# Gathered weights by indirect transfers instead of selection products, in an AdaLN and FFN kernel

## The edit

- The weights of tiles 4 to 15 are no longer gathered by products. GpSimd issues twelve indirect transfers, one for each tile, each of 128 rows of 64 numbers from `W_rows` in memory (session rows, and one row of zeros for channels past the length) into `w_raw`; DVE works out the row numbers (`find_rows`). ScalarE makes the high parts (`spread_rows`), DVE the low parts (`spread_rows_low`).
- The index table comes in two loads, the first with what the selection of tiles 0 to 3 needs; `W_sess` is loaded ahead of the first tile of x.
- The mids of tiles 0 to 3 are copied out to `mid_first` and the broadcast term is added later at once (`add_kept`); `product_kept` comes one tile later.
- Warm-up products: 13 instead of 16 and 2 instead of 4.
- The identity in M1 is added in PSUM by DVE (`plus_one`), not by a product.
- The places of the G, weight-folding, splitting and gate steps in the tile loop are moved; the last half of the last store is issued from ScalarE's queue.

```diff
     LANG_BIAS, SCALE0, SCALE1, NEG = 5.0, 4.0, 2.0, -3.0e38
-    WARM_UP, KEEP_WARM = 16, 4
+    WARM_UP, KEEP_WARM = 13, 2
     SETS = ((0, 2), (2, 4), (4, 8), (8, 12), (12, 16))
     FOLD = D // 2
+    LATE = 4
...
         wg = sb("wg", [P, NT, 2, 2, H], f32r)
+        FROM = SETS[1][1]
+        row_f, row_ok, row_id = sb("row_f", [P, NT]), sb("row_ok", [P, NT]), sb("row_id", [P, NT], mybir.dt.uint32)
+        w_raw = sb("w_raw", [P, NT - FROM, H])
...
-        GATHER_AT = {0: 1, 2: 2, 6: 3, 8: 4}
-        G_AT = 4
-        WB_AT = {9: 0, 10: 1, 11: 2, 12: 3}
+        GATHER_AT = {0: 1}
+        ROWS_AT = {2: 2, 5: 3, 7: 4}
+        G_AT = 3
+        WB_AT = {8: 0, 9: 1, 10: 2, 11: 3}
...
-                    sp.wait_ge(out_saved, NT)
-                    sp.dma_start(out_tiles[:, t, OA:D], o_sb[:, t % 3, OA:D]).then_inc(stored[t % 3], 16)
...
-            sp.dma_start(id_b[:, :], ids).then_inc(ids_in, 16)
+            sp.dma_start(id_b[:, 0:FIRST_ID], ids[:, 0:FIRST_ID]).then_inc(ids_in, 16)
+            sp.dma_start(id_b[:, FIRST_ID:N_ID], ids[:, FIRST_ID:N_ID]).then_inc(more_in, 16)
...
             pool.wait_ge(xl_ready, 1)
-            for k in (1, 2):
-                for j in range(2):
-                    select_half(k, j)
-            for k in (3, 4):
-                for j in range(2):
-                    pool.wait_ge(y_done, 2 * (k - 2) + j)
-                    select_half(k, j)
+            for j in range(2):
+                select_half(1, j)
+            pool.wait_ge(row_ready, 1)
+            for k, (first, end) in enumerate(SETS[2:]):
+                for t in range(first, end):
+                    g.indirect_dma_start(w_raw[:, t - FROM, :], None, w_rows, bass.IndirectOffsetOnAxis(row_id[:, t:t + 1], 0)).then_inc(rows_in[k], 16)
...
-            for k in range(2):
+            for k in range(NC):
                 low_part(w_l[:, k, :], w_nat[:, k, :], w_h[:, k, :], (wh_ready, k + 1), wl_ready)
-            for k in range(2):
-                low_part(w_l[:, k + 2, :], w_nat[:, k + 2, :], w_h[:, k + 2, :], (wh_ready, k + 3), wl_ready)
-                low_part(wb_l[:, k, :], wbase[:, k, :], wb_h[:, k, :], (wbh_ready, k + 1), wbl_ready)
-            for k in range(2, NC):
+            for k in range(NC):
                 low_part(wb_l[:, k, :], wbase[:, k, :], wb_h[:, k, :], (wbh_ready, k + 1), wbl_ready)
...
+            act.dma_start(w_sess[:, :, :], w_sess_in).then_inc(sess_in, 16)
             act.dma_start(xn[:, 0, :], x_tiles[:, 0, :]).then_inc(x_in[0], 16)
-            act.dma_start(w_sess[:, :, :], w_sess_in).then_inc(sess_in, 16)
...
+            def spread_rows(k):
+
+                first, end = SETS[k]
+                act.wait_ge(rows_in[k - 2], 16 * (end - first))
+                for b in range(2):
+                    a.activation(wg[:, first:end, 0, b, :], w_raw[:, first - FROM:end - FROM, :], ACT.Copy,
+                                 scale=pair[:, b:b + 1]).then_inc(spread_ready, 1)
...
-                act.wait_ge(m1_done, d + 1)
+                act.wait_ge(m1_plus, d + 1)
...
-                if t == 0:
+                if t == 1:
...
+                if t in ROWS_AT:
+                    spread_rows(ROWS_AT[t])
...
-                if 9 <= t < 9 + NC:
-                    split_w(t - 9)
-                if 11 <= t < 11 + NC:
-                    split_wb(t - 11)
-                if t == 13:
+                if 7 <= t < 7 + NC:
+                    split_w(t - 7)
+                if 10 <= t < 10 + NC:
+                    split_wb(t - 10)
+                if t == 14:
                     tanh0(0)
...
+            last = NT - 1
+            act.wait_ge(out_saved, NT)
+            act.dma_start(out_tiles[:, last, OA:D], o_sb[:, last % 3, OA:D]).then_inc(stored_last, 16)
...
+            def find_rows():
+
+                dve.wait_ge(more_in, 16)
+                v.tensor_scalar(row_f[:, :], sess_tok, float(C), in_quad, ALU.mult, ALU.add).then_inc(row_step, 1)
+                v.tensor_scalar(row_ok[:, :], lens_tok, in_quad, None, ALU.is_gt).then_inc(row_step, 1)
+                dve.wait_ge(row_step, 2)
+                v.scalar_tensor_tensor(row_f[:, :], row_f[:, :], float(-S * C), row_ok[:, :], ALU.add, ALU.mult).then_inc(row_step, 1)
+                dve.wait_ge(row_step, 3)
+                v.tensor_scalar(row_id[:, :], row_f[:, :], float(S * C), None, ALU.add).then_inc(row_ready, 1)
+
+            def spread_rows_low(k):
+
+                first, end = SETS[k]
+                dve.wait_ge(spread_ready, 2 * k)
+                for b in range(2):
+                    v.scalar_tensor_tensor(wg[:, first:end, 1, b, :], w_raw[:, first - FROM:end - FROM, :], pair[:, b:b + 1],
+                                           wg[:, first:end, 0, b, :].bitcast(fp32), ALU.mult, ALU.subtract).then_inc(spread_low, 1)
...
-                if t == 0:
+                if t < LATE:
+                    v.tensor_copy(mid_first[:, t, :], bank_mid[:, 0:NM]).then_inc(mid_saved, 1)
+                    return
+                if t == LATE:
                     dve.wait_ge(kept_in, 16 * QB)
                 v.scalar_tensor_tensor(mid[:, t, :], mid[:, t, :], b2_col, bank_mid[:, 0:NM], ALU.mult, ALU.add).then_inc(mid_saved, 1)
+
+            def add_kept():
+
+                dve.wait_ge(kept_in, 16 * QB)
+                dve.wait_ge(mid_saved, LATE)
+                v.scalar_tensor_tensor(mid[:, 0:LATE, :], mid[:, 0:LATE, :], b2_col, mid_first[:, :, :], ALU.mult,
+                                       ALU.add).then_inc(first_saved, 1)
...
+            def plus_one(d):
+
+                dve.wait_ge(m1_done, d + 1)
+                at = slice(d * P, (d + 1) * P)
+                v.tensor_tensor(bank_m1[d % 2][:, at], bank_m1[d % 2][:, at], ident[:, :], ALU.add).then_inc(m1_plus, 1)
...
-                    dve.wait_ge(ident_ready, 1)
-                    v.tensor_copy(ident_r[:, :], ident[:, :]).then_inc(id_r_ready, 1)
...
-                if 10 <= t < 10 + NC:
-                    add_wb(t - 10)
+                if 9 <= t < 9 + NC:
+                    add_wb(t - 9)
                 if t in (10, 11):
                     rank_first(0, t - 10)
                 if t in (12, 13):
                     rank_second(0, t - 12)
-                if t == 14:
-                    gate0(0)
-                if t == 15:
+                if t - 1 in ROWS_AT:
+                    spread_rows_low(ROWS_AT[t - 1])
+                if t == 7:
+                    add_kept()
+                if t == 8:
+                    dve.wait_ge(ident_ready, 1)
                     v.tensor_copy(b0_l[K0:P, :].rearrange("p (a n) -> p a n", n=HP),
                                   ident[HP:P, 0:HP].unsqueeze(1).to_broadcast([HP, D // HP, HP])).then_inc(b0l_ready, 1)
                     dve.wait_ge(b0h_ready, 1)
                     v.scalar_tensor_tensor(b0_l[0:K0, :], b0_t[0:K0, :], SCALE0, b0_h[0:K0, :].bitcast(fp32), ALU.mult,
                                            ALU.subtract).then_inc(b0l_ready, 1)
+                if t == 15:
+                    gate0(0)
                 if t >= 1:
                     mask_y(t - 1)
                 if t >= 2:
                     save_mid(t - 2)
             gmt_low(0)
+            plus_one(0)
...
+            plus_one(1)
+            rank_second(1, 0)
...
+            plus_one(2)
...
+            plus_one(3)
...
-                    if k == 1:
-                        pe.wait_ge(spread_top, 2)
-                        pe.wait_ge(spread_bottom, 1)
-                    elif k == 3:
-                        pe.wait_ge(g_sum, 2)
-                    else:
-                        pe.wait_ge(spread_ready, 2 * (k - 1))
+                    pe.wait_ge(spread_top, 2)
+                    pe.wait_ge(spread_bottom, 1)
...
-                pe.wait_ge(spread_ready, 4)
+                pe.wait_ge(spread_ready, 2)
...
-                    pe.wait_ge(spread_ready, 2 * [first <= t < end for first, end in SETS].index(True))
+                    k = [first <= t < end for first, end in SETS].index(True)
+                    pe.wait_ge(spread_ready, 2 * k)
+                    if k >= 2:
+                        pe.wait_ge(spread_low, 2 * (k - 1))
...
-                    pe.wait_ge(spread_ready, 2 * (len(SETS) - 1))
...
-                    pe.wait_ge(id_r_ready, 1)
...
-                mm(bank_m1[d % 2][:, at], ident_r[:, :], ident_r[:, :], start=True, stop=False, skip_group_check=True)
...
-                        last = mm(bank_m1[d % 2][:, :], a[:, k, at], b[:, k, :], start=False, stop=(k == NC - 1 and part == 2),
-                                  skip_group_check=True)
+                        last = mm(bank_m1[d % 2][:, :], a[:, k, at], b[:, k, :], start=(k == 0 and part == 0),
+                                  stop=(k == NC - 1 and part == 2))
...
-                if t == 0:
+                if t == 1:
...
+    quads, quad_lens = (v.reshape(-1, 4).T.repeat(32, axis=0) for v in (ids, a["_lenS"]))
```

(57 more changed lines are left out.)

## The program it belongs to

```python
xm = x * (arange(32)[None, :] < lens_channels)[:, :, None]   # channels past the count are dropped
W, b = W_sess[ids], b_sess[ids]
h   = gelu(einsum('bct,bch->bht', xm, W) + b[:, :, None])
y0  = (einsum('bht,hs->bst', h, W2) + b2[None, :, None]) * tmask
x   = x + lora_top2_of_4(y0; A, B, Wr)
x   = x + (x @ (W with top 2 of 8 loras)) applied to (x @ (W_base + 0.5 * irfft(coefs * mask) enc) + b_base)
```

## Baseline

| | before |
|---|---|
| time, median of 3 (lowest to highest) | 162.07 us (161.38 to 165.87) |
| profiled execution: its own time | 161.49 us |
| profiled execution: span | 159.2 us |
| TensorE (PE) busy | 152.6 us, 96% |
| VectorE (DVE) busy | 113.7 us, 71% |
| ScalarE (ACT) busy | 68.3 us, 43% |
| GpSimd (POOL) busy | 48.2 us, 30% |
| granted TensorE clock | 1.00 throughout |
| share of TensorE in the chain that ended last | 85% |

### Profiler output for the unedited kernel

How to read it: one execution, slowest core, us unless ns; L and a number is a source line. 1 busy time by engine, 2 the same in 40 slices (tenths; PEclk the granted TensorE clock), 3 DMA queues, 4 the chain that set the end, 5 groups by cost and what they waited for, 6 DMA issues and landing times.

```text
span 159.2 us, 3984 instructions
## 1 busy us (share of the span) xinstructions
PE 152.6 (96%) x1566; PEld 134.8 (85%) x1566; DVE 113.7 (71%) x315; ACT 68.3 (43%) x154; POOL 48.2 (30%) x50
## 2 busy tenths in 40 slices
PE   6999899999999799999999999999999999999992
PEld 6987687787787587888998999989999989999991
DVE  0698383789999983895756786768776687765663
ACT  0589754999798444333422203221142202211120
POOL 1350432111469492333333323314332033300000
PEclk9999999999999999999999999999999999999999
DMA  4973999982201600000250111711011110111105
GB/s 140 325 234 116 274 278 391 399 347 78 70 0 25 247 0 4 0 0 0 45 222 0 68 66 33 296 70 66 13 53 70 66 54 16 66 70 66 66 0 198
DMA packets 8369, 18.03 MB, mean 113 GB/s; under 512 B 1176, under 2 KB 1952, under 8 KB 7840
## 3 DMA queue, kind: packets, MB, share of 16 engines
q1 hardware_dynamic: 7616, 16.98, 31.0%
q10 hardware_dynamic: 736, 0.81, 1.5%
HBM read 13.58 MB, written 4.21 MB: 112 GB/s over the span
## 4 chain that ended last, share of the span: by engine, by line
PE 85%; DMA 3%; DVE 3%; POOL 2%; ACT 2%; SPq 1%; issue 1%; POOLq 0%; DVEq 0%; ACTq 0%
PE bank L997 36%; PE bank L967 8%; PE bank L882 7%; PE bank L825 6%; PE bank L840 6%; PE bank L916 5%; PE bank L853 4%; PE bank L921 4%; DMA mid<-kept_rows 2%; PE bank L892 2%; PE bank L787 2%; ACT hact L373 1%; PE bank L903 1%; PE bank L808 1%; DMA kept_rows<-kept 1%; POOL gm L283 1%
## 5 line engine op out<-in xcount | busy, mean ns | idle before, releaser
L456 ACT ACTIVATE g<-top 128x1 f32<-128x1 f32 x16 | 4.7, 295 | 55.7 <-DVE top L713 55.7
L373 ACT ACTIVATE hact<-bank,h_bias 128x512 f32<-128x512 f32 x32 | 20.3, 692 | 2.5 <-PE bank L825 2.3
L997 PE MATMUL bank<-mxh,x1h 128*128 128x392 f32 (+1 forms) x64 | 20.6, 322 | 0.0
L997 PE MATMUL bank<-mxh,wb_h 128*128 128x392 f32 (+1 forms) x64 | 20.6, 322 | 0.0
L840 PEld LDWEIGHTS bank<-small,hact 128*64 128x64 f32 x512 | 16.2, 138 | 4.6 <-issue 4.0
L997 PE MATMUL bank<-mxl,x1h 128*128 128x392 f32 (+1 forms) x64 | 19.9, 311 | 0.0
L997 PE MATMUL bank<-mxl,wb_h 128*128 128x392 f32 (+1 forms) x64 | 19.9, 311 | 0.0
L997 PE MATMUL bank<-mxh,wb_l 128*128 128x392 f32 (+1 forms) x64 | 19.9, 311 | 0.0
L997 PE MATMUL bank<-mxh,x1l 128*128 128x392 f32 (+1 forms) x64 | 19.9, 311 | 0.0
L290 POOL TENSOR_TENSOR wb_l<-w_nat,wb_h 128x512 fp32r<-128x512 f32 x8 | 10.2, 1281 | 29.2 <-ACT wb_h L390 29.2
L840 PE MATMUL bank<-small,hact 128*64 128x64 f32 x512 | 18.4, 225 | 0.0
(11 more groups left out here) (133 smaller groups left out, 339.0 us busy)
## 6 DMA issues: line engine op xcount, KB each, us to landing
xn<-in_x SPq DMA_DIRECT2D x15, 256.0 KB, 4.3
out<-wbase SPq DMA_DIRECT2D x15, 256.0 KB, 2.0
xt<-in_x_t SPq DMA_DIRECT2D x2, 1024.0 KB, 6.5
w_nat<-in_x_t SPq DMA_DIRECT2D x2, 1024.0 KB, 5.0
wbase<-in_W_base SPq DMA_DIRECT2D x4, 256.0 KB, 5.6
w_nat<-in_W SPq DMA_DIRECT2D x4, 256.0 KB, 6.2
mid<-kept_rows SPq DMA_DIRECT2D x4, 136.0 KB, 3.4
xt<-in_dft SPq DMA_DIRECT2D x1, 512.0 KB, 5.1
```

The source lines that it names most:

```text
L373: a.activation(hact[:, t % 3, j, :], bank_a[t % 2][j][:, :], ACT.Gelu, bias=h_bias[:, 2 * t + j:2 * t + j + 1]).then_inc(h_ready, 1)
L997: last = mm(slots[t % 3][h][:, 0:(NX0, NX1)[h]], lhs[grp % 2][:, k, n * P:(n + 1) * P], rhs[:, k, half_x[h]], start=(k == 0 and part == 0) ...
```

## A guess before measuring

TensorE was taken to bound the kernel up to about 49 us and, alone, from 58 us on. The terms, 4.9 - 1.2 - 1.0 + 0.5 = 3.2 us net gain, gave 158.8 us, range 156.6 to 161.8.

## Timing with the edit

The kernel now needs 4.4% more time.

| | before | after |
|---|---|---|
| time, median (lowest to highest, 4 runs each) | 162.34 us (161.38 to 165.87) | 169.05 us (168.48 to 170.09) |
| ratio, 95% interval | | 1.0441 (1.0359 to 1.0523) |
| profiled execution: its own time, span | 161.49, 159.2 us | 169.27, 167.5 us |
| TensorE / VectorE / GpSimd busy | 152.6 / 113.7 / 48.2 us | 152.9 / 117.3 / 53.7 us |
| granted TensorE clock, mean | 1.00 | 0.968 |

The account below looks back on a forecast made before the run.

Parts of the forecast that it names:

- the term for VectorE: Tile loop before 49 us: six low-part subtractions, 2.1 us, and late add, 0.4, half hidden by slack; 1.2 us booked as loss.
- the first one, that TensorE bounds the kernel up to about 49 us: Start to about 49 us: TensorE bounds the kernel; 4.9 us comes off its path, though not all reaches the end.
- Off TensorE's path, 4.9 us in the first 49 us: First 49 us: fewer warm-up products, gather products and a wait of 0.71 us for a mid leave TensorE's path, 4.9 us.
- The warm-up part: Kernel start: three of sixteen warm-up products go, 1.1 us, and two of four after the first gather, 0.5 us.
- The gather products that went after tiles 6 and 8: TensorE's chain: two gathers of eight products, 1.04 us each, leave it, 2.1 us.
- The DMA term, 1 us: From 20 to 30 us, DMA full: row transfers add 0.4 MB in small pieces, 1 us booked as loss.
- The rival, twelve slow transfers on GpSimd and 164 us: Before tile 4: transfers far over 1 us each, rows near 25 us, TensorE still 5 us, 164 us; chance of slower 0.05.
- The last term, 0.5 us from the identity products and the last store: From 58 us on: removed identity products give 0.4 us, the final store issued from another engine 0.1 us.

## Afterwards

### Why the prediction was wrong

The forecast was 158.8 us (156.6 to 161.8), from 3.2 us of net gain; the change cost 6.7 us (ratio 1.0441, 1.0359 to 1.0523).

**The main cause.** The change puts two things into VectorE's step of tile 8, low parts of gathered rows and the low part of the weight b0 (earlier: tile 15), and a block of GpSimd work beside it: ScalarE's splits of the last layer's weight into high parts moved from tiles 9 to 12 to tiles 7 to 10, and GpSimd's low parts follow them. VectorE's four operations there take 6.1 us, TensorE stands still for 4.34 us (the second of two holes; the first, of 3.19 us, comes from x tile 7 landing late), and the granted clock is 0.50 (1.2 GHz) from 46 to 50 us. With b0's part alone put back at tile 15 the kernel took 164.60 us. With the splits alone put back, and b0's part left at tile 8, the four operations took 3.0 us and the kernel 164.73 us. Each takes back 4.3 to 4.5 of the 6.7 us, both together no more (164.88 us). So it is the meeting with GpSimd that costs. How the 4.3 us divide between the 3.1 us of VectorE's step and the fallen clock behind it was not tried.

**The steps of the prediction that failed** are two. The larger one is the term for VectorE. It said that VectorE's added work, 2.1 us of low parts and 0.4 us for the late add, would cost about 1.2 us. The operations were sized about right by work: one pair of low parts takes 0.88 us where GpSimd is idle, so three pairs come to 2.6 us. But the term left out that VectorE and GpSimd slow each other and that b0's part and the splits are moved into the same microseconds. The trace before already showed it: the low part of an x tile takes 0.69 us mostly and 1.14 us at 49.59 us, beside GpSimd, and b0's copy 0.98 us. Rows of the kernel before:

```profile
48.89 1.28 POOL L274 TENSOR_TENSOR select<-w_nat,select 128x512 fp32r<-128x512 f32 x1 [0.19 <-ACT select L360]
...
49.59 1.14 DVE L499 TENSOR_TENSOR xl<-xn,xh 128x512 fp32r<-128x512 f32 x1
50.13 2.97 POOL L274 TENSOR_TENSOR wb_l<-wbase,wb_h 128x512 fp32r<-128x512 f32 x2
...
50.65 0.68 DVE L515 TENSOR_TENSOR wbase<-wbase,bank 128x512 f32<-128x512 f32 x1
...
55.71 0.98 DVE L667 CAST b_l<-ident 64x512 fp32r<-64x512 f32 x1
```

The Trainium skill, page "SBUF — State Buffer", section "SBUF: two separate sides", says that the two engines share a port pair as an exclusive lock for a whole instruction, against VectorE operations in a two-port mode, and against those with two SBUF inputs where GpSimd's operation reads SBUF. The trace agrees: two low parts of rows (two SBUF inputs each) go from 0.88 to 2.93 us, while the base-weight add, which reads PSUM and one SBUF input, takes 0.68 us beside GpSimd at 50.65 us in the kernel before, as elsewhere.

The other step that failed is the first one, that TensorE bounds the kernel up to about 49 us, so that work taken off it there counts. Even with b0's low part put back at tile 15 the kernel took 164.60 us, 5.8 us more than forecast and more than the kernel before. From x tile 7 on the late tile and then VectorE set the pace, and none of the 4.9 us booked shows at the end.

**Off TensorE's path, 4.9 us in the first 49 us.** The first half was gained, the second not. By tile 4 TensorE is 0.4 us ahead with the G product of 1.99 us already behind it, 2.4 us in all. The warm-up part was oversized: tile 0 starts 0.9 us sooner, not 1.6, and the fewer passes are not the reason for all of it. With 16 and 4 warm-up products again, 32 passes took 5.57 us where 26 had taken 5.61 (before: 6.07 for 32), tile 0 started 0.4 us later, and the kernel took 169.38 us for 169.05. Then x tile 7 sets the pace. The gather products that went after tiles 6 and 8 made 2.1 us. Those after tile 6 had stood where TensorE now waits: a hole of 3.2 us is there. Those after tile 8 brought nothing either: from the first products of tile 7 to those of tile 9 it is 5.97 us before and 6.15 after, with 0.43 us of a weight-folding product added and the clock still at half for the first products of tile 7 (1.19 us for 0.74).

**The DMA term, 1 us.** The kind was right and the size too small: ScalarE splits x tile 7 (makes its high part) 2.4 us later (28.48 for 26.04 us). Half of this is a later issue (20.57 us for 19.34), half a longer way from issue to split (7.9 us for 6.7). Its reason, the row transfers, does not show. With the twelve row transfers left out and b0's low part back at tile 15 the kernel took 164.37 us, as against 164.60 with them, and the way from issue to split was 7.4 us for 7.9. Issuing x tile 7 ahead of 1.25 MB of weights left the first hole at 2.98 us, a tile later; the 1.4 us by which that kernel was faster lie in the second hole, where one of b0's operations just missed GpSimd's. Moving the product for the broadcast rows back to tile 0 left the split of x tile 7 at 28.57 us. In all profiles of the changed kernel and its variants with this order of loads the issue lies between 19.55 and 22.01 us and the way is 7.4 to 8.2 us; why it is longer than before is open.

**The rival, twelve slow transfers on GpSimd and 164 us.** The direction was right, the mechanism was not. One transfer takes 0.94 to 1.12 us on GpSimd, the rows of tiles 4 to 7 were used at 17.67 us, and TensorE did not wait for them.

**The last term, 0.5 us from the identity products and the last store.** From the first to the second transpose of the gates, where the identity products were, the stretch went from 18.61 to 18.13 us, so 0.5 us came. The 16 tiles behind it took 79.36 us instead of 79.02, and from the start of the last output adds to the end it was 3.4 us instead of 3.3, so the end sees none of it: from the first transpose on both profiles take 100.9 us. What lengthened the 16 tiles by 0.3 us was not tried.

**The clock.** It falls only in or behind the holes. With 16 and 4 warm-up products again the kernel took 169.38 us at the same mean clock, 0.969. With b0's low part back at tile 15, idle products in the first hole kept it at 1.00 there and won nothing (165.45 us against 164.60), as VectorE and ScalarE were full behind it. The Trainium skill, page "TensorE: Matmul & The Clock Gate", section "What's actually happening", calls the throttled level the default, which activity releases; the rows agree, 0.50 from 46 to 50 us, behind the second hole, and 1.00 again from 52 us on.

**The whole loss, by the profiles.** From the low part of x tile 7 to the first transpose of the gates the kernel before takes 31.55 us, VectorE 29.18 us busy in it; the changed one takes 37.46 us. That is 5.9 of the 8.3 us by which the spans differ, and x tile 7 is the other 2.4. With b0's low part back at tile 15 it takes 32.57 us, VectorE 30.81 us busy. So about 1 us is left there for VectorE's new work and the fallen clock behind the first hole, and the late x tile makes 1.4 us in that profile. Together this is 2.4 us, near the 1.6% that is left.

### What to carry to other kernels

Before moving a VectorE operation or a GpSimd operation by some steps, look at what the other of the two does in those microseconds: here the same four operations took 3.0 or 6.1 us. Work taken off the busiest engine is worth only what it stands on at that time, and here 1.0 us of products had stood where a late load made TensorE wait. In an in-order list, a wait for a load that is needed two tiles later (x tile 7) also stops what comes behind it (the gelu of tile 5): ask where the wait stands and not only when the data is needed.

### What the runs showed of the hardware

- VectorE operations beside GpSimd ones: two low parts of 128 x 256 rows take 0.88 us alone and 2.93 us beside GpSimd's differences of 128 x 512; a 64 x 512 copy 0.42 and 1.39 us; a 64 x 512 scaled difference 0.68 and 1.77 us. GpSimd's side takes 1.79 us for one that takes 1.28 us alone. Which of the two starts first matters: the scaled difference took 1.77 us when GpSimd's operation had started 0.04 us ahead of it (42.77 and 42.81 us), and 0.68 us when it started ahead by 0.27 and 0.40 us, in two variants of the kernel. The profile books the added time as busy time: VectorE looks 8.99 of 10 us full. In the chain of waits of the kernel after much of it stands as "issue", at times at which the timeline has VectorE in one of these operations (start us, us, what):

```profile
38.84 1.03 issue
39.87 1.50 DVE wg L545
...
41.43 1.38 issue
42.81 0.04 DVE b_l L727
42.85 1.66 issue
```

- An indirect transfer of 128 rows of 256 bytes keeps GpSimd for 0.94 to 1.12 us with 0.30 us between two. Twelve of them used 0.9% of the sixteen DMA engines' span.
- The time of the warm-up passes varies from execution to execution by more than six passes change it: 26 passes took 4.55 to 5.91 us in eight profiles of the changed kernel and its variants, and 32 took 5.57 us in the profile with them put back and 6.07 us in the kernel before.
